# Adjacency transposes redistributed over a batch's slots, layer norm statistics aggregated on GpSimd, and one scaling moved ahead of an exponential

## What was changed

Before, every slot from the last of batch 0 on had one adjacency transpose, and the last slot of batches 1 to 4 had two. After it, batches 1 to 6 have 1, 2, 0, 0, 1, 0, 2, 2 over their slots, and batches 1 to 4 one more in slot 1. The number by the end of each batch is the same. The four aggregation instructions of each half on VectorE are replaced by one addition that sums the means and the scaled variances of the two interleaved halves that each statistics instruction returns; GpSimd makes mean and variance of these sums, with five operations ahead of the power where there were two. The scaling of the first half's rows of the next batch on ScalarE stands ahead of the exponential of slot 4 instead of behind it.

```diff
+    beside = (1, 2, 0, 0, 1, 0, 2, 2)
     for k in range(B * T):
         j, i = k // T, k % T
-        n = 0 if k < T - 1 else 2 if 1 <= j <= 4 and i == T - 1 else 1
+        if j == 0:
+            n = 1 if i == T - 1 else 0
+        elif j == B - 1:
+            n = 1
+        else:
+            n = beside[i] + (1 if i == 1 and j <= 4 else 0)
         turns.append(range(done, done + n))
...
-        mv = sb("mv", [P, 2, T, 2])
+        sums = sb("sums", [P, 2, T, 2])
+        apart = sb("apart", [P, 2, T])
...
+                    if i == 4 and nxt:
+                        scale_xp(j + 1, 0)
                     if i == 3:
                         exp_of_h(j - 1, 1)
...
-                    if i in (4, 5) and nxt:
-                        scale_xp(j + 1, i - 4)
+                    if i == 5 and nxt:
+                        scale_xp(j + 1, 1)
...
             def inverse_std(layer, j, g):
                 tiles = slice(g * HT, (g + 1) * HT)
                 pool.wait_ge(stat_ready[layer], j * 2 + (g + 1))
-                nc.gpsimd.tensor_scalar(var_eps[:, layer, tiles], mv[:, layer, tiles, 1], EPS, 1.0, ALU.add, ALU.mult
+                nc.gpsimd.tensor_scalar(neg_mean[:, layer, tiles], sums[:, layer, tiles, 0], -0.5, 0.0, ALU.mult, ALU.add
                                         ).then_inc(eps_ready[layer], 1)
-                nc.gpsimd.tensor_scalar(neg_mean[:, layer, tiles], mv[:, layer, tiles, 0], -1.0, 0.0, ALU.mult, ALU.add
+                nc.gpsimd.tensor_scalar(var_eps[:, layer, tiles], sums[:, layer, tiles, 1], 1.0 / F, EPS, ALU.mult, ALU.add
                                         ).then_inc(eps_ready[layer], 1)
-                pool.wait_ge(eps_ready[layer], (j * 2 + (g + 1)) * 2)
+                pool.wait_ge(eps_ready[layer], (j * 2 + g) * 5 + 2)
+                nc.gpsimd.tensor_tensor(apart[:, layer, tiles], stats[:, layer, tiles, 4], neg_mean[:, layer, tiles], ALU.add
+                                        ).then_inc(eps_ready[layer], 1)
+                pool.wait_ge(eps_ready[layer], (j * 2 + g) * 5 + 3)
+                nc.gpsimd.tensor_tensor(apart[:, layer, tiles], apart[:, layer, tiles], apart[:, layer, tiles], ALU.mult
+                                        ).then_inc(eps_ready[layer], 1)
+                pool.wait_ge(eps_ready[layer], (j * 2 + g) * 5 + 4)
+                nc.gpsimd.tensor_tensor(var_eps[:, layer, tiles], var_eps[:, layer, tiles], apart[:, layer, tiles], ALU.add
+                                        ).then_inc(eps_ready[layer], 1)
+                pool.wait_ge(eps_ready[layer], (j * 2 + (g + 1)) * 5)
                 nc.gpsimd.tensor_tensor(rstd[:, layer, tiles], var_eps[:, layer, tiles], neg_half[:, tiles], ALU.pow
...
                 dve.wait_ge(half_stats[layer], j * 2 + (g + 1))
-                for r in tiles:
-                    last = nc.vector.bn_aggr(mv[:, layer, r, :], stats[:, layer, r, :])
-                last.then_inc(stat_ready[layer], 1)
+                half = slice(g * HT, (g + 1) * HT)
+                nc.vector.tensor_tensor(sums[:, layer, half, :], stats[:, layer, half, 1:3], stats[:, layer, half, 4:6], ALU.add
+                                        ).then_inc(stat_ready[layer], 1)
```

## What the kernel has to compute

```python
def _L0_gnn_ref(x, adj, W_a, bias):
    Xp = jnp.einsum('bnf,fo->bno', x, W_a)
    A = jnp.einsum('bno,bmo->bnm', Xp, Xp)
    mag = jnp.linalg.norm(A, axis=2, keepdims=True)
    A = A / (mag * jnp.swapaxes(mag, 1, 2))
    e = jnp.where(A >= 0, A, NEG_SLOPE * A)
    att = jnp.where(adj > 0, e, MASK_VAL)
    att = jax.nn.softmax(att, axis=2)
    h = jnp.einsum('bnm,bmf->bnf', att, x) + bias
    return jax.nn.elu(h)

def _L1_gnn_ref(x, adj, weight, bias):
    support = jnp.einsum('bni,io->bno', x, weight)
    out = jnp.einsum('bnm,bmo->bno', adj, support)
    return out + bias
x = _layernorm(x + _L0_gnn_ref(x, adj, L0_gnn_W_a, L0_gnn_bias), axis=-1)
x = _layernorm(x + _L1_gnn_ref(x, adj, L1_gnn_weight, L1_gnn_bias), axis=-1)
```

## Where the time went without the edit

| | before |
|---|---|
| median of 3 runs, us | 448.48 (448.34 to 448.5) |
| profiled execution, us | 449.36 |
| its span, us | 447.5 |
| busy: PE, DVE | 407.5 (91%), 378.9 (85%) |
| busy: ACT, POOL | 263.3 (59%), 102.9 (23%) |
| chain that ended last | PE 49%, DVE 33%, ACT 7%, issue 7%, DMA 2%, POOL 1% |
| HBM traffic over the span | 189 GB/s |

### Its profile

One profiled execution on the slowest core, in us unless ns is written; L12 is line 12 of the kernel. 1 busy time (PEld: TensorE's weight loads), 2 busy tenths in 40 slices (PEclk: granted clock), 3 DMA queues, 4 the chain that ended last, 5 costly groups with the idle time before them and its releaser, 6 DMA issues.

```text
span 447.5 us, 13563 instructions
## 1 busy us (share of the span) xinstructions
PE 407.5 (91%) x5585; PEld 320.7 (72%) x5585; DVE 378.9 (85%) x856; ACT 263.3 (59%) x424; POOL 102.9 (23%) x161
## 2 busy tenths in 40 slices
PE   8698898999998999899998999989997999999872
PEld 7487696967966697766976689766977667577531
DVE  1478899998899988998899988997989979998723
ACT  2285656665557565676558655675657655465242
POOL 0202010311014410351112610253112601044062
PEclk9898999999999999999999999999999999999987
DMA  6968459688867769868897859877686748961311
GB/s 185 244 205 206 126 156 255 195 231 207 241 185 227 193 168 261 224 192 226 224 222 205 223 150 280 195 229 204 178 237 203 216 106 217 232 159 50 96 47 47
DMA packets 83133, 85.56 MB, mean 191 GB/s; under 512 B 7808, under 2 KB 74880, under 8 KB 83072
## 3 DMA queue, kind: packets, MB, share of 16 engines
q1 hardware_dynamic: 82096, 84.24, 71.3%
q10 hardware_dynamic: 976, 0.46, 0.4%
HBM read 80.48 MB, written 4.19 MB: 189 GB/s over the span
## 4 chain that ended last, share of the span: by engine, by line
PE 49%; DVE 33%; issue 7%; ACT 7%; DMA 2%; POOL 1%; SPq 0%; DVEq 0%; ACTq 0%; POOLq 0%
PE bank_u L418 16%; PE h_ps L404 12%; DVE masked L801 8%; DVE p_t L811 6%; DVE adj_t L822 4%; PE s_ps L370 3%; PE s_ps L377 3%; PE s_ps L376 3%; DVE masked L795 3%; ACT score L576 2%; DVE stats L848 2%; PE bank_e L321 2%; PE s_ps L380 2%; DVE xp_t L834 2%; PE bank_e L351 2%
## 5 line engine op out<-in xcount | busy, mean ns | idle before, releaser
L580 ACT ACTIVATE masked<-masked,neg_max 128x1024 f32<-128x1024 f32 x64 | 73.6, 1150 | 77.7 <-DVE neg_max L801 77.7
L418 PE MATMUL bank_u<-adj_t,x 128*128 128x512 f32 x224 | 101.7, 601 | 4.6 <-ACT x L603 4.3
L801 DVE CUSTOM_DVE_ANT_0 masked<-score,masked 128x1024 f32<-128x1024 f32 x64 | 78.2, 1221 | 27.8 <-ACT score L576 27.1
L404 PE MATMUL h_ps<-x_rep,p_t 32*128 32x129 f32 x3072 | 97.8, 275 | 0.0
L404 PEld LDWEIGHTS h_ps<-x_rep,p_t 32*128 32x128 f32 x3072 | 90.9, 188 | 8.7 <-issue 7.3
L576 ACT ACTIVATE score<-s_ps 128x1024 f32<-128x1024 f32 x64 | 65.2, 1019 | 39.9 <-PE s_ps L380 26.8
L822 DVE STREAM_TRANSPOSE adj_t<-adj_quad 128x1024 f32<-128x1024 f32 x64 | 77.9, 1224 | 2.6 <-DMA adj_quad<-in_adj_dram 2.6
L811 DVE STREAM_TRANSPOSE p_t<-masked 128x1024 f32<-128x1024 f32 x64 | 78.1, 1220 | 0.9
L418 PEld LDWEIGHTS bank_u<-adj_t,x 128*128 128x128 f32 x224 | 41.5, 193 | 49.8 <-issue 44.0
L729 POOL TENSOR_SCALAR var_eps<-mv 128x4 f32<-128x4 f32 x32 | 10.2, 318 | 204.6 <-DVE mv L852 204.2
L723 POOL TENSOR_TENSOR rmag<-magsq,neg_half 128x4 f32<-128x4 f32 x16 | 20.9, 1334 | 126.5 <-DVE magsq L834 126.5
(11 more groups left out here) (101 smaller groups left out, 526.4 us busy)
## 6 DMA issues: line engine op xcount, KB each, us to landing
adj_nat<-in_adj_dram SPq DMA_DIRECT2D x64, 512.0 KB, 4.9
adj_quad<-in_adj_dram SPq DMA_DIRECT2D x256, 128.0 KB, 3.1
x_rep<-in_x_dram SPq DMA_DIRECT2D x68, 128.0 KB, 4.3
x_nat<-in_x_dram SPq DMA_DIRECT2D x30, 128.0 KB, 3.4
out_dram<-z SPq DMA_DIRECT2D x56, 64.0 KB, 1.8
out_dram<-x1b SPq DMA_DIRECT2D x6, 64.0 KB, 1.8
x_nat<-in_x_dram ACTq DMA_DIRECT2D x2, 128.0 KB, 3.5
b_sb<-in_L_gnn_bias_dram SPq DMA_DIRECT2D x2, 64.0 KB, 5.3
```

The source lines that it names most:

```text
L404: mm = pe.matmul(h_ps[:, a, 0:F + 1], p_t[group, half, (a + s) % Q * T + t, :], rows_x, start=(c == 0), stop=(c == C - 1))
L418: mm = pe.matmul(dst[:], x1[:, m, :], adj_t[:, (j * 2 + half) % RING, m, :], start=(m == 0), stop=(m == T - 1))
L580: nc.scalar.activation(masked[:, i % 2], masked[:, i % 2], ACT.Exp, scale=-1.0, bias=neg_max[:, j % 2, i:i + 1]).then_inc(exp_ready, 1)
L801: nc.vector.tensor_tensor_reduce(masked[:, i % 2], score[:, kept(i)], masked[:, i % 2], -1.0, TOP, ALU.add, ALU.min, neg_max[:, j % 2, i:i ...
```

## Forecast, written ahead of the run

It took VectorE to bound slots 2 to 5 of a steady batch and TensorE the stretch before; 448.5 less 10 us from the batches plus 1 us in the tail gave 439.5 us, range 435.5 to 444.0.

## Measured

The edit cost 1.2% of the run time.

The changed kernel takes 454.21 us (median of 6 runs, 453.66 to 455.57) against 448.62 us before: a ratio of 1.0125, 95% interval 1.0104 to 1.0146. It is slower by 5.6 us where 9 us were forecast as a gain. The profiled execution took 454.22 us, its span is 452.3 us (447.5 before).

What follows compares the result with a forecast made beforehand.

Steps and rivals of the forecast that it cites:

- VectorE sets slots 2 to 5 and gives up 2.6 us there; 1.8 us per batch.: Steady batches: moved transposes and cheaper aggregation free 2.6 us of VectorE; 1.8 us gained per batch for five, 1 us first.
- Slot 1 absorbs most of its 2.3 us; 0.4 us is left over.: Slot 1, first four steady batches: two more transposes, 2.3 us, mostly covered by 1.43 us VectorE idle and 0.28 us aggregation.
- The rival that I named: Eight or nine transposes in four slots, three buffers: VectorE waits about 1.5 us per batch beyond savings, 452 us; slower 0.08.
- GpSimd's longer chain costs 1 us after VectorE's saving.: Tail: three more GpSimd operations per half, near 0.3 us each, exposed about twice, cost 1 us after VectorE's saving.
- In the steady batches the aggregation gives 0.28 us per half.: Steady batches: VectorE's four aggregation instructions, about 0.38 us, become one add of perhaps 0.1 us, saving 0.28 us per half.
- The scaling ahead of the exponential: nothing.: Scaling moved ahead of the exponential falls where ScalarE idles, so it changes nothing.

## Review

### Why the prediction was wrong

**Main cause.** The forecast counted VectorE's work and not the transfers that feed it. The change puts three adjacency transposes one behind the other in slot 1 of batches 1 to 4, with a ring of three buffers, so the third needs a block whose buffer slot 0 has only just freed. In batches 3 and 4 this block was still under way (waits of 1.8 and 0.8 us), and its three loads took the queue for up to 6.6 us, so that the rows for the masks of later slots came late too (4.6 us in six waits, the longest of them 2.1 us in batch 4). With the new distribution alone the kernel took 452.89 us; with the extra transpose of those batches moved from slot 1 to slot 5 and nothing else changed, 444.65 us, 8.2 us less, against 448.53 us before the change. Of this, by the traces, 2.7 us are waits for the third block, 2.9 us VectorE's own work on it and 1.8 us shorter slots 3. In the whole change the six batches, which were to give 10 us, lost 0.9 us; with the blocks' transfers cut to a quarter of their bytes they gave 4.5 us. So about 5.4 us of the forecast were lost to late transfers and 5.5 us to a gain that had been counted too high. The second cause is the aggregation on GpSimd, which by itself made the kernel 2.3 us slower (450.83 us). The sum of the two, 1.28%, agrees with the 1.25% of the whole change within their intervals.

**"VectorE sets slots 2 to 5 and gives up 2.6 us there; 1.8 us per batch."** VectorE did bind there, and the removed transposes did shorten those slots, but the size was wrong. With the blocks' transfers cut to a quarter, so that few are late, the six batches take 4.5 us less in sum: 1.5 us each in batches 5 and 6, which have two transposes in slot 1, 1.2 us in batches 2 and 4, which have three, 0.2 us in batch 3, and batch 1 becomes 1.1 us slower. Slot 3 gives 0.9 us, but slot 2 only 0.42 of its 1.15: between the maximum and the transpose of the probabilities stands the exponential of ScalarE, and the adjacency transpose had filled that time. Without it VectorE waits 0.62 us. The 11.8 us of such waits in the changed kernel (none before) are the other side of the 12 transposes moved out of slots 2 and 5; those of slot 5 cost nothing, as TensorE sets the pace there.

**"Slot 1 absorbs most of its 2.3 us; 0.4 us is left over."** This is the step that failed. The remainder had been added up wrongly, as 2.3 - 1.43 - 0.28 leaves 0.6 us, and with that VectorE's work was right: slot 1 takes 6.48 us with three transposes, against 5.92, so 0.56 us. In batch 1, whose slot 1 had only 0.56 us free, it takes 6.47 against 5.05. But the sum had no term for the transfers. The block for the third transpose can be asked for only when slot 0's transpose has freed its buffer; in batch 4 that was at 215.4 us, the last of its four transfers was issued at 217.1 us and landed 4.45 us later, and the block was there at 221.6 us, where VectorE wanted it at 220.8. Behind it the rows of masks for slot 5 were issued 4.7 us later than before and took 10.26 us to land, which held slot 3 for 2.13 us. In batches 5 and 6, where slot 1 has two transposes, rows came late too, but by 0.4 and 0.6 us.

What stands ahead on the queue matters as well. In batch 3, whose slot 1 took 8.41 us, the buffer was free at 162.5 us, but the queue was still issuing eight stores of the output and came to the block at 164.1 us; 1.6 us of late issue stand against 1.81 us of waiting. In batches 1 and 2, which have no such stores ahead, the third block came in time. With a quarter of the bytes batch 3 still waited 0.82 us, its load issued 1.9 us after the buffer was free. No run moved the stores, so what they cost isn't measured.

**The rival that I named was the right one, at the wrong chance.** It said that transfers would come late with eight or nine transposes in four slots (it is eight at most), for 452 us; the prediction gave slower a chance of 0.08. The busy share of the DMA engines that it quoted, 0.80, is a mean over 30.5 us and hides two things. One is the bursts: before the change the share was 0.77 from 204 to 219 us and 1.08 from 219 to 232 us; after it 1.00 from 205 to 221.6 us and 1.12 from there to 236.9 us, where the late transfers lie. The other is a load that can't be issued yet. Issuing the rows of masks one slot earlier, with the same bytes, took all the waits for them away; the kernel took 449.86 us, 4.4 us less, of which by the trace 3.0 us are shorter slots and 1.3 us eight products at a higher clock (told below). The Trainium skill, page DMA: Bandwidth & Descriptors, section Queues, rings and completion order, says that each DMA engine takes a queue's descriptors in the order of the ring; this trace fits it, in that a load issued right behind three blocks needed 10.26 us at a median of 5.7, but doesn't show the order itself. The bytes count too: with a quarter of the blocks' bytes and the same number of issues in the same order the kernel took 447.12 us.

**"GpSimd's longer chain costs 1 us after VectorE's saving."** The direction was right, the size less than half. From slot 1 of batch 7 on the aggregation alone makes the kernel 2.4 us longer, the whole change 4.5 us; the other 2.1 us are 0.8 us in slot 2 of batch 7, where rows of masks came late, and 1.3 us in eight products of TensorE. The parts in the trace, late against before: 0.3 us at slot 1 of batch 7; 1.2 us where the statistics for the second layer of batch 5 end; 3.0 us when its normalisation starts, the further 1.8 us being GpSimd's chain, told in the last section; 2.1 us behind the wait for the last adjacency blocks, which was 0.7 us shorter this time; 2.8 us when batch 7's first products can start, by three more operations of 0.20 us each with 0.07 us between them, less 0.2 us that VectorE saves; 4.2 us behind eight products; 4.8 us at the end, by another such chain. So the chain was exposed three times, not twice.

The eight products took 6.70 us against 5.28. TensorE had been idle before them for 3.8 us after the change and 4.25 us before it. The granted clock in the two traces, first after the change, then before it (window in us, its length, then busy us and number of instructions for TensorE, its weight loads, VectorE, ScalarE and GpSimd, then granted clock, DMA share, GB/s):

```profile
430.70:437.10 6.40, 6.04 (x7) 2.53 (x8) 0.00 (x0) 3.59 (x9) 5.68 (x10) 0.50 0.17 41
```

```profile
428.20:431.40 3.20, 3.11 (x4) 1.50 (x5) 0.00 (x0) 2.66 (x8) 2.81 (x6) 0.50 0.09 20
```

At the lower of the clock's two levels, 0.50 or 1.2 GHz, TensorE spent 6.4 us in one case and 3.2 us in the other, and then had its full 2.4 GHz; that accounts for the 1.4 us. Why the low level lasted longer here no run shows. In the traces of the six other kernels the same products took 5.1 to 5.4 us, also in the three that have the same chain on GpSimd, so these 1.4 us can't be put down to the aggregation. With batches 5 to 7 aggregated on VectorE again the kernel took 451.6 us instead of 454.21.

**"In the steady batches the aggregation gives 0.28 us per half."** VectorE did save most of it (0.38 us for four, 0.17 us for the one that replaced them, so 0.2 us), and slots 0, 4 and 5 became shorter by 0.19, 0.19 and 0.15 us. But slots 6 and 1 became longer by 0.14 and 0.19 us, as TensorE sets the pace there. Six batches won 0.5 us in all.

**"The scaling ahead of the exponential: nothing."** This agrees, in so far as the two other parts account for the whole within about 2 us; it wasn't run alone.

### What to carry to other kernels

When work moves between slots, follow its buffers as well as its engine: from the moment a buffer is freed to the next use there must be an issue, a landing and whatever stands ahead on the same queue, here 6.2 us; a busy share of the DMA engines that is a mean over a long stretch doesn't show this. Filler work between a request to another engine and its answer was free here, so move filler from where it is the bottleneck's to such places (here slot 5) rather than to a slot that merely has some idle time. A chain of small operations on GpSimd is cheap in the middle of a kernel and paid in full, once for each time it is exposed, at its end.

### What the runs showed of the hardware

The addition that replaced the aggregation took 0.17 us, but once, among 32, it took 1.33 us. GpSimd was working on a large addition of two tensors from SBUF at that moment, and VectorE's addition of two such tensors ended with it. A GpSimd operation beside VectorE's maximum stretches likewise, from 0.19 to 1.20 us. The timeline of the changed kernel near the end:

```profile
404.17 2.36 POOL L769 TENSOR_TENSOR x1b<-x,b_sb 128x1024 f32<-128x1024 f32 x1
...
405.22 1.33 DVE L874 TENSOR_TENSOR sums<-stats 128x8 f32<-128x8 f32 x1
...
406.91 1.20 POOL L743 TENSOR_SCALAR var_eps<-sums 128x4 f32<-128x4 f32 x1
...
410.35 1.65 ACT L611 ACTIVATE z<-z,shift,rstd 128x128 f32<-128x128 f32 x4 [1.10 <-POOL shift L758]
```

The addition of eight numbers per partition ends at 406.55 us, with GpSimd's at 406.53. The kernel before has the same large addition at that point, and its four aggregations, which read one tensor, are not held:

```profile
402.13 2.37 POOL L748 TENSOR_TENSOR x1b<-x,b_sb 128x1024 f32<-128x1024 f32 x1
...
404.01 0.38 DVE L852 BATCH_NORM_AGGREGATE mv<-stats 128x2 f32<-128x6 f32 x4
```

So from the end of the statistics to the shift GpSimd's chain takes 5.1 us after (405.22 to 410.32) and 3.3 us before (404.01 to 407.28). The Trainium skill, page GPSIMD Engine Reference, section Specifications, says that GpSimd shares its SBUF interfaces with VectorE, with contention where a VectorE instruction has two SBUF inputs. The traces agree, and add the size: 1.33 us instead of 0.17 in this one case.
